# Self-attention in row and column groups, with the maximum of every second step subtracted on GpSimd

**Profile.** How to read it: one execution, slowest core, us unless ns; L and a number is a source line. 1 busy time by engine, 2 the same in 40 slices (tenths; PEclk the granted TensorE clock), 3 DMA queues, 4 the chain that set the end, 5 groups by cost and what they waited for, 6 DMA issues and landing times. The chain is left out here.

```text
span 1011.7 us, 15673 instructions
## 1 busy us (share of the span) xinstructions
PE 983.9 (97%) x5096; PEld 806.0 (80%) x5096; DVE 592.7 (59%) x973; ACT 429.5 (42%) x1239; POOL 381.9 (38%) x375
## 2 busy tenths in 40 slices
PE   5999999989999999999999999999999989999998
PEld 3777777877888888888888888888888768888787
DVE  3766666636776676666766657667666873343100
ACT  2777777751532533533533433533432543333100
POOL 6422222253652642642642633634523422222200
PEclk8999999989999999999999999999999999999999
DMA  6000000211120210210210210200200112222001
GB/s 202 13 11 11 11 10 10 63 52 52 41 61 5 63 43 0 73 31 0 73 31 0 73 31 0 81 23 13 80 0 1 33 32 70 65 71 67 11 32 42
DMA packets 49954, 39.98 MB, mean 40 GB/s; under 512 B 4128, under 2 KB 40096, under 8 KB 49920
## 3 DMA queue, kind: packets, MB, share of 16 engines
q1 hardware_dynamic: 49536, 38.48, 12.9%
q0 software_dynamic: 384, 1.05, 0.4%
HBM read 37.43 MB, written 2.10 MB: 39 GB/s over the span
## 5 line engine op out<-in xcount | busy, mean ns | idle before, releaser
L617 PE MATMUL bank<-cross_wo_hl,cross_outT_hl 128*128 128x512 f32 x768 | 191.7, 398 | 1.0 <-POOL cross_wo_hl L611 0.6
L617 PE MATMUL bank<-hsT_hl,cross_wqkv_hl 128*128 128x512 f32 x768 | 188.2, 394 | 0.0
L617 PEld LDWEIGHTS bank<-cross_wo_hl,cross_outT_hl 128*128 128x128 f32 x768 | 143.1, 188 | 35.5 <-POOL cross_wo_hl L611 1.6
L617 PEld LDWEIGHTS bank<-hsT_hl,cross_wqkv_hl 128*128 128x128 f32 x768 | 141.9, 188 | 29.3
L932 ACT ACTIVATE cross_scores<-cross_scores,cross_negmax 128x128 f32<-128x128 f32 x256 | 99.8, 391 | 127.2 <-DVE cross_negmax L870 127.2
L792 POOL TENSOR_TENSOR cross_qT<-rotated,rotated_other_half 128x512 f32<-128x512 f32 x64 | 82.8, 1293 | 161.9 <-DVE rotated_other_half L834 161.9
L617 PE MATMUL bank<-hsT_hl,ff_gate_upT_hl 128*128 128x512 f32 (+1 forms) x528 | 120.4, 390 | 2.7 <-DVE ff_gate_upT_hl L1134 2.7
L617 PEld LDWEIGHTS bank<-hsT_hl,ff_gate_upT_hl 128*128 128x128 f32 (+1 forms) x528 | 97.7, 185 | 25.0 <-DVE ff_gate_upT_hl L1134 3.1
L942 ACT CAST cross_outT_hl<-bank 128x512 fp32r<-128x512 f32 x64 | 37.1, 580 | 143.4 <-PE bank L617 142.5
L832 DVE TENSOR_TENSOR rotated<-bank,cosT 128x512 f32<-128x512 f32 x80 | 55.2, 691 | 71.3 <-PE bank L617 71.1
L617 PE MATMUL bank<-ctxT_hl,cross_wqkv_hl 128*128 128x512 f32 x384 | 94.3, 394 | 1.1 <-PEq L74 1.1
(11 more groups left out here) (115 smaller groups left out, 1534.9 us busy)
## 6 DMA issues: line engine op xcount, KB each, us to landing
staged_rows<-in_wq SPq DMA_DIRECT2D x32, 256.0 KB, 2.9
staged_rows<-in_wo SPq DMA_DIRECT2D x32, 256.0 KB, 2.7
staged_rows<-in_wg SPq DMA_DIRECT2D x10, 256.0 KB, 2.9
staged_rows<-in_wu SPq DMA_DIRECT2D x10, 256.0 KB, 2.9
staged_rows<-in_wd SPq DMA_DIRECT2D x10, 256.0 KB, 2.8
ctx_tok<-in_ctx SPq DMA_DIRECT2D x8, 256.0 KB, 2.6
staged_rows<-in_wk SPq DMA_DIRECT2D x8, 256.0 KB, 3.1
staged_rows<-in_wv SPq DMA_DIRECT2D x8, 256.0 KB, 3.1
```

The source lines that it names most:

```text
L617: i = nc.tensor.matmul(out, stationary[:, a], moving[:, b], start=(first and k == 0), stop=(last and k == 2))
```

**Starting point.**

| what | value |
|---|---|
| profiled execution, its time | 1013.56 us |
| its span | 1011.7 us |
| TensorE busy over the span | 983.9 us (97%) |
| VectorE, ScalarE, GpSimd busy | 592.7, 429.5, 381.9 us |
| granted clock, mean | 0.992 of full speed |
| copy of transposed probabilities, 128x512, ScalarE | 580 ns |
| one 128x512 operation of GpSimd in self-attention | 1040 ns |
| cross-attention's float32r products of 512 columns, TensorE | 768 in 188.2 us |

**Computes.**

```python
...
        scale = HEAD_DIM ** (-0.5)
        q = (hidden_states @ Wq).reshape(b, s, NUM_HEADS, HEAD_DIM)
        kv = hidden_states @ Wkv
        k, v = (kv[..., :HEAD_DIM], kv[..., HEAD_DIM:])
        scores = jnp.einsum('bqhd,bkd->bhqk', q, k) * scale
        ...
        bias = slopes[:, None, None] * (pos[None, None, :] - pos[None, :, None]).astype(jnp.float32)
        causal = pos[None, :] <= pos[:, None]
        scores = jnp.where(causal[None, None], scores + bias[None], -jnp.inf)
        attn = jax.nn.softmax(scores, axis=-1)
        out = jnp.einsum('bhqk,bkd->bqhd', attn, v).reshape(b, s, h)
        return out @ Wo
...
    x = x + _L0_attn_ref(_layernorm(x, axis=-1), L0_attn_Wq, L0_attn_Wkv, L0_attn_Wo)
    x = x + _L0_xattn_ref(_layernorm(x, axis=-1), ctx_4096, ctx_4096, ...)
    x = x + _L0_ffn_ref(_layernorm(x, axis=-1), ...)
```

**Patch.** Queries are now produced already transposed, for two sequences at a time, by float32r products of high and low parts with the weights stationary; the separate transposes of queries go. A step of eight heads (an octet, 32 in all) has its scores from four float32 matmuls of 256 columns that use 32 rows of the array each, into four PSUM banks. The values, padded to 32 columns, are the stationary side of the weighted sums: for every 16 heads four float32 matmuls of 512 columns, each in 32 columns of the array; their result is copied out and transposed back before it is divided by the sums. In every second step of four heads GpSimd adds the negated maximum and ScalarE then does one exponential of 512 columns instead of four of 128. The output product goes in three float32r products instead of one float32. ScalarE makes the bias tables, GpSimd makes the low parts of the context, the transposed probabilities have one PSUM bank, loops are unrolled, and 24 transposes of the identity precede the first real work.

```diff
-    SC, TB, OB, G = ps[0:2], ps[2:4], ps[4:6], ps[6:8]
+    SC, TB, ON, G0, G1 = ps[0:4], ps[4], ps[5], ps[6], ps[7]
...
-        kexp = sb("self_k_by_head_hl", [P, 2, 2, QUAD, P], F32R)
-        v = sb("self_v_and_ones", [P, SEQS, HD1 + 1])
+        kexp = sb("self_k_by_head", [P, 2, 2, P])
+        v = sb("self_v_and_ones", [P, 2, 2 * HD1])
+        S = sb("self_scores", [P, SLOTS1, QUAD, P])
...
+            def subtract_max(n):
+                pool.wait_ge(sem["max1"], n + 1)
+                nc.gpsimd.tensor_tensor(S[:, n % SLOTS1], S[:, n % SLOTS1], negmax[:, n % SLOTS1, :].unsqueeze(2).to_broadcast([P, QUAD, P]),
+                                        ALU.add).then_inc(sem["shifted1"], 1)
...
+            for u in range(OCTETS * SEQS):
+                b, o = u // OCTETS, u % OCTETS
+                if u >= 1:
+                    subtract_max(2 * u + 1)
+                if o == 0 and b + 1 < SEQS:
+                    keys_by_head(b + 1)
+                if 2 <= u < 2 + KT:
+                    wo_low(u - 2)
+                if o == 1 and b >= 2:
...
+                if o == 2:
+                    ctx_low(b)
...
+            def bias_scores(n):
+                i = n % 2
+                dve.wait_ge(sem["scores1"], n // 2 + 1)
+                if n >= SLOTS1:
+                    dve.wait_ge(sem["probs_transposed1"], n - SLOTS1 + 1)
+                dve.wait_ge(sem["bias"], QUAD * (min(n, STEPS - 1) + 1))
+                nc.vector.tensor_tensor(S[:, n % SLOTS1].rearrange("p (i a) k -> p i (a k)", i=2), m["psum"][:, 2 * i:2 * i + 2, 0:2 * P],
+                                        bias[:, QUAD * (n % STEPS):QUAD * (n % STEPS) + QUAD, :].rearrange("p (i a) k -> p i (a k)", i=2),
+                                        ALU.add).then_inc(sem["biased1"], 1)
+
+            def max_of(n):
+                dve.wait_ge(sem["biased1"], n + 1)
+                nc.vector.tensor_reduce(negmax[:, n % SLOTS1, :], S[:, n % SLOTS1], AX.X, ALU.max, negate=True).then_inc(sem["max1"], 1)
...
+            def normalise(k):
+
+                o = ON[:].rearrange("p (h c d) -> p h c d", h=QUAD, c=HALF)
...
+                    dve.wait_ge(sem["attn"], k)
...
+                    dve.wait_ge(sem["attn_transposed"], k // 2)
+                nc.vector.tensor_tensor(attn[:].rearrange("p (i c h d) -> p i h c d", i=2, c=HALF, h=QUAD)[:, k % 2], o[:, :, :, 0:HD1],
...
+            for u in range(OCTETS * SEQS):
...
+                bias_scores(2 * u)
...
+                max_of(2 * u)
...
+                bias_scores(2 * u + 1)
+                max_of(2 * u + 1)
+                if u >= 4 and u % 2 == 0:
+                    normalise((u - 4) // 2)
...
+            def make_bias(first, last):
+                if first == 0:
+                    act.wait_ge(sem["consts_loaded"], 16)
+                for h in range(first, last):
+                    nc.scalar.mul(bias[:, h, :], rel, slopes[h]).then_inc(sem["bias"], 1)
...
+            def copy_q(i, bank):
+                c, t = i // KT, i % KT
+                act.wait_ge(sem["q1"], i + 1)
+                if c >= 2:
+                    act.wait_ge(sem["scores1"], 2 * OCTETS * (c - 1) - OCTETS + t + 1)
+                nc.scalar.copy(qT[:, c % 2, t, :], bank[:, 0:2 * P]).then_inc(sem["qT"], 1)
...
+            def copy_probsT(n):
+                act.wait_ge(sem["probs_transposed1"], n + 1)
+                if n >= HALF:
+                    act.wait_ge(sem["pv1"], n // HALF)
+                nc.scalar.copy(PT[:, n % HALF], TB[:]).then_inc(sem["probsT1"], 1)
+
+            def exp_of(n):
+                if n % 2 == 1 and n >= 3:
+                    act.wait_ge(sem["shifted1"], (n - 1) // 2)
+                    nc.scalar.activation(S[:, n % SLOTS1], S[:, n % SLOTS1], ACT.Exp).then_inc(sem["exp1"], 1)
+                    return
+                act.wait_ge(sem["max1"], n + 1)
+                for j in range(QUAD):
+                    e = nc.scalar.activation(S[:, n % SLOTS1, j, :], S[:, n % SLOTS1, j, :], ACT.Exp, bias=negmax[:, n % SLOTS1, j:j + 1])
+                e.then_inc(sem["exp1"], 1)
+
+            def copy_outT(k):
+                act.wait_ge(sem["pv1"], k + 1)
+                if k >= 1:
+                    act.wait_ge(sem["outT_turned1"], k)
+                nc.scalar.copy(oT[:], ON[:]).then_inc(sem["outT1"], 1)
...
+            for u in range(OCTETS * SEQS):
...
+                if u >= 1:
+                    copy_probsT(2 * u - 2)
+                if u >= 3 and u % 2 == 1:
+                    copy_outT((u - 3) // 2)
...
+                exp_of(2 * u)
...
+                if u >= 1:
+                    copy_probsT(2 * u - 1)
+                exp_of(2 * u + 1)
...
+            def q_product(i, bank):
+
+                c, j = i // KT, i % KT
+                pe.wait_ge(sem["w1_low"], j + 1)
+                pe.wait_ge(sem["xnT_low"], 2 * c + 2)
+                for t in range(KT):
+                    e = products(nc, bank[:, 0:2 * P], w[:, j, :, t], hsT[:, :, t, 2 * c * P:2 * (c + 1) * P], t == 0, t == KT - 1)
+                e.then_inc(sem["q1"], 1)
...
+            def scores(u):
+
+                b, o = u // OCTETS, u % OCTETS
+                pe.wait_ge(sem["qT"], KT * (b // 2) + o + 1)
+                pe.wait_ge(sem["kexp"], b + 1)
+                if u >= 1:
+                    pe.wait_ge(sem["biased1"], 2 * u)
+                for i in range(HALF):
+                    e = nc.tensor.matmul(SC[i][:, 0:2 * P], qT[32 * i:32 * i + 32, b // 2 % 2, o, (b % 2) * P:(b % 2 + 1) * P],
+                                         kexp[32 * i:32 * i + 32, b % 2].rearrange("p a k -> p (a k)"), start=True, stop=True)
+                e.then_inc(sem["scores1"], 1)
+
+            def turn_probs(n):
+                pe.wait_ge(sem["exp1"], n + 1)
+                if n >= 1:
+                    pe.wait_ge(sem["probsT1"], n)
+                for j in range(QUAD):
+                    i = nc.tensor.transpose(TB[:, j * P:(j + 1) * P], S[:, n % SLOTS1, j, :], ident[:])
+                i.then_inc(sem["probs_transposed1"], 1)
+
+            def weighted_sums(k):
+
+                pe.wait_ge(sem["probsT1"], HALF * (k + 1))
+                pe.wait_ge(sem["v"], k // 2 + 1)
+                if k >= 1:
+                    pe.wait_ge(sem["attn"], k)
+                for c in range(HALF):
+                    e = nc.tensor.matmul(ON[32 * c:32 * c + 32, :], v[:, k // 2 % 2, :], PT[:, c, :], start=True, stop=True)
+                e.then_inc(sem["pv1"], 1)
+
+            def turn_outT(k):
+                pe.wait_ge(sem["outT1"], k + 1)
+                transpose4(ON, oT, "outT_turned1")
+
+            def attn_transposes(b):
...
+                    for k, (i, j) in enumerate(((0, 0), (0, 1), (1, 0))):
+                        e = nc.tensor.matmul(G0[:], attnT(i, b)[:, t], wo[:, j, t], start=(t == 0 and k == 0), stop=(t == KT - 1 and k == 2))
...
+            for i in range(WARM):
+                nc.tensor.transpose(SC[i % 2][:, 0:P], ident[:], ident[:])
+            xn_transposes(0, G0)
+            xn_transposes(1, G1)
+            k_product(0, TB)
+            q_product(0, ON)
+
+            scores(0)
...
+                if u >= 3 and u % 2 == 1:
+                    weighted_sums((u - 3) // 2)
+                if u >= 1:
+                    turn_probs(2 * u - 2)
+
+
+                if u == 0:
+                    q_product(1, G0)
+                    q_product(2, G1)
+                    pe.wait_ge(sem["qT"], 2)
...
+                if u >= 1:
+                    turn_probs(2 * u - 1)
+                if u + 1 < OCTETS * SEQS:
+                    scores(u + 1)
+
+                if o == 0 and b >= 2:
+                    out_product(b - 2, (2, 3))
+                if u >= 3 and u % 2 == 1:
+                    turn_outT((u - 3) // 2)
...
-                        for part in range(2):
-                            keys = kexp[:, bass.ds(b % 2, 1), part].rearrange("p s h k -> p (s h k)")
-                            i = nc.tensor.matmul(SC[s % 2][:], qT[:, s, :], keys, start=(part == 0), stop=(part == 1))
-                        i.then_inc(sem["scores1"], 1)
...
-                        for j in range(QUAD):
-                            c = (QUAD * (r % HALF) + j) * (HD1 + 1)
-                            i = nc.tensor.matmul(OB[r // HALF][:, c:c + HD1 + 1], PT[:, r % 2, j, :], v[:, bass.ds(owner, 1), :].rearrange("p b d -> p (b d)"),
-                                                 start=True, stop=True)
-                        i.then_inc(sem["pv1"], 1)
...
-    own = (i[:, None] % (QUAD * HD1) // HD1 == np.arange(QUAD)[None, :]).astype(np.float32) * np.float32(SCALE1)
+    own = (i[:, None] % (2 * HD1) // HD1 == np.arange(2)[None, :]).astype(np.float32) * np.float32(SCALE1)
```

More of the change, by code:

```diff
@@ L41 @@
 MAX_POS = 512
+OCTETS = HEADS // 8
+SLOTS1 = 4
+WARM = 24
 EPS = 1e-5
@@ L106, in self_attention, with attnT @@
         pos = sb("positions", [P, SEQS], I32)
```

(342 more changed lines are left out.)

432 lines of the change are left out of this document (120 added, 312 removed).

**Predicted.** TensorE was taken to bound self-attention; a sequence falling from 25.55 to 21.2 us saves 4.3 x 8 = 34 us, 36 with the ends, giving 978 us, 955 to 1005 in 8 of 10 cases.

**Effect.** Change in run time: -4.6%.

The changed kernel takes 969.49 us (median of 3, 967.3 to 969.91) against 1014.11: a ratio of 0.9544, 95% interval 0.9501 to 0.9588. The profiled span falls from 1011.7 to 968.1 us, 43.6 us.

The account below looks back on a forecast made before the run.

Parts of the forecast that it names:

- That TensorE bounds the stage: Self-attention: TensorE sets the pace, busy 24.83 of 25 us, with VectorE at 16.47 and ScalarE at 17.53.
- The sizes of the side-by-side matmuls: Self-attention: four row groups together cost 0.5 us an octet's scores; four column groups, two sets a sequence, about 2.0 us.
- TensorE's sum: Self-attention: cheaper scores, weighted sums, query and output products take some 8 us off TensorE's sequence, to about 17.5.
- The other side: Self-attention: groups don't run together, TensorE needs about 29 us a sequence, kernel takes 1045 us; slower had chance 0.12.
- halved clock: TensorE: gaps in its work might halve its clock, doing the same as 1045 us or worse; no chance of its own.
- the loss from imperfect overlap: Self-attention: three engines near 17 us, one probability bank and single-buffered scores won't overlap fully, so 21.2 us a sequence.
- The ends: Start and end: bias tables and longer tail eat the earlier start; table transposes leave the end; saving 36 after 34.
- The exponentials: Self-attention, ScalarE: 16 of at most 0.39 us beside four of about 0.6 a sequence; GpSimd has room at 1.04 a pass.

**Why the prediction was right in its sign and range, and where it was off.**

**The cause.** The kernel went from 1014.11 to 969.49 us (ratio 0.9544) because TensorE, which set the pace of self-attention, now runs four small matmuls side by side, for the scores in four row groups, for the weighted sums in four column groups. With all score matmuls put in one row group the kernel took 1005.13 us, with the weighted sums spread over all columns (their stationary side 128 columns wide and not 32) 1007.63 us, with both 1047.02 us, more than before the change. All of the gain lies ahead of cross-attention, whose first product starts 43.7 us earlier.

**That TensorE bounds the stage: right.** It was busy 24.83 of 25 us before the change. With both kinds of matmuls in series it is busy 25.00 of 25, and the period of a sequence grows from 19.56 to 29.28 us, 9.7 us for 10.0 us of work added (4 x 1.28 + 2 x 2.44). About 1.5 of the 9.7 is the granted clock, 0.95 there against 1.00.

**The sizes of the side-by-side matmuls: nearly right.** The prediction took 0.5 us for an octet's scores and 1.0 us for 16 heads' sums. Measured from the first matmul to the next product they are 0.64 and 1.00 us, and in series 1.92 and 3.44. Four row groups thus gain 3.0 times, and the sums 3.4 times, not four. The Trainium skill, "TensorE: Matmul & The Clock Gate", section "Measured speedup vs the span model", gives 3.07 times for four row groups of 512 columns; the trace here agrees at 256 columns of float32.

**TensorE's sum: near, by luck.** The prediction took some 8 us off TensorE's sequence and so came to 17.5 us, but the savings that it lists (4.5 for the sums, 2 for the scores, 2.3 for the queries, 1.0 for the output) make 9.8, which would have left 15.7. The terms of the kernel before were too large, as they were read as the length of a row, which ends after the next matmuls have begun: a step's weighted sums count 0.96 us by their row and 0.81 us to the next start. Measured, TensorE is busy 18.3 us a sequence; the period in series less its clock loss and the 10.0 us added gives 17.8.

**The other side: its price right, in part by luck.** The prediction said that without concurrency TensorE needs about 29 us a sequence and the kernel takes 1045 us. The run in series had 29.28 us and 1047.02 us. But the 29 was made of 11.8 us added to 17.5, where 10.0 were added to some 17.8 and the lower clock gave the last 1.5. The groups did run together, so this side did not come about. Nor did its halved clock: with gaps in TensorE's work the granted clock was still 1.00 from 65 to 163 us.

**The step that missed: the loss from imperfect overlap, mis-sized.** The prediction put 3.7 us a sequence on top of TensorE's 17.5, 21.2 in all, because it saw three engines near 17 us, one bank for the transposed probabilities and scores that are not double-buffered. The period is 19.56 us, so a sequence saves 5.9 us instead of 4.3, 47 instead of 34 us over eight. TensorE sits idle 6.2 us in five periods (91.59 of 97.75 busy), 1.2 a sequence, and 5.5 of the 6.2 are waits for ScalarE's copy out of the one bank. The other two engines were not near 17: VectorE has 15.5 us a sequence, not 17, and ScalarE 15.3, where the prediction had at most 17.5. Whether this distance or the order of the engines' programs kept the loss small was not tried. TensorE's wait for the copy, from 65.03 to 162.78 us (us in total, times, longest):

```profile
PE banks L581 <- ACT self_probsT L423: 5.5, 8, 1.2
```

**The ends, mis-sized the other way.** Start and end together were to bring 2 us. Eight periods save 47.4 us and the start of cross-attention moves 43.7, so they cost 3.7. GpSimd's first once-a-sequence x_rstd operation, some 2.25 sequences in, should come 13 us earlier at the new pace and comes 6.4 earlier (71.4 to 65.0 us): the start loses about 7 us. From 25 to 50 us TensorE is busy 20.84 us, where it was busy 24.32 before, while ScalarE, which makes the bias tables too, is busy 22.65. The second octet's scores begin 7.4 us after the first (16.55 and 23.95 us) behind 36 query products and two copies. The halved clock at the start is no reason: the key and query products at 10.63 us run at it (24 in 5.46 us, where 12 take 1.67 us later), but so did the query products of the kernel before (8 in 5.93 us, where 4 take 1.96 later). What makes up the 7 us was not tried. The end wins about 3 us, with the 16 table transposes of 3.62 us no longer in it. The two misses partly cancel: 13 us too little for the pace and 6 too much for the ends give 978 us against 969.49.

**The exponentials: a small part, as it stood.** The prediction gave the GpSimd subtraction no gain of its own. With four exponentials in every step the kernel took 974.41 us (0.9613 of the time before, against 0.9544), so it brings about 5 us. ScalarE was no longer far from TensorE: 22.11 against 24.68 us of 25 without the subtraction.

**What to carry to other kernels.**

When the fullest engine is TensorE and its matmuls use few rows or few columns of the array, price them as a set side by side (here about a third of the series time, not a quarter) and as a set in series, because that decides the sign: 969 or 1047 us. Take the price of a row of matmuls from its start to the start of the next one. When the work of the bound engine shrinks toward that of others, take their sums first: here TensorE's 17.8 us beside 15.5 and 15.3 gave a period of 19.56, a tenth more, where a fifth had been charged; this is one case. Charge the start apart. Work moved from a side engine to an idle one returns only what that engine really held up, here about 5 of 17 us.

**What the runs showed of the hardware.**

Using fewer rows did not shorten one matmul: with all scores in one row group eight instructions of 32 rows and 256 columns took 1.92 us, 0.24 each, while eight of 128 rows and 512 columns took 3.44 us, 0.43 each or 0.21 for 256 columns. The granted clock also fell to half in stretches in which TensorE was counted as busy throughout, which I had not expected. With the scores in one row group:

```profile
24.00:28.00 4.00, 3.93 (x24) 0.98 0.01 3
28.00:32.00 4.00, 4.00 (x14) 0.50 0.00 0
32.00:36.00 4.00, 4.00 (x16) 0.50 0.00 0
```

Here the columns are the window, its length, TensorE's busy time, the granted clock and the DMA share and rate; 0.50 is 1.2 of 2.4 GHz. The same eight score instructions took 3.78 us there. In the changed kernel, with more gaps (3.49 and 2.06 us busy in the windows from 24 and 28 us), the clock was 1.00. With scores and sums both in series there were such stretches later too, 0.93 in the mean from 100 to 125 us with TensorE busy 25.00 of 25. No run here tells what sets this apart.
